# A decoder layer with routed experts: token rows split once and transposed by DMA, in place of TensorE transposes in every feed-forward tile

**Trace summary.** One profiled execution on the slowest core, in us unless ns is written; L12 is line 12 of the kernel. 1 busy time (PEld: TensorE's weight loads), 2 busy tenths in 40 slices (PEclk: granted clock), 3 DMA queues, 4 the chain that ended last, 5 costly groups with the idle time before them and its releaser, 6 DMA issues.

```text
span 828.7 us, 14914 instructions
## 1 busy us (share of the span) xinstructions
PE 710.5 (86%) x5058; PEld 398.9 (48%) x5059; DVE 475.1 (57%) x1031; ACT 341.8 (41%) x538; POOL 254.2 (31%) x326
## 2 busy tenths in 40 slices
PE   1858996898878987889777789988999999999992
PEld 1423443343344444344355556655666666666660
DVE  4966766589876989779878775443222322222220
ACT  4113655067244671466544363542333333333330
POOL 2001541335232451425400016860232223223222
PEclk9956999899989999999897599999999999999996
DMA  7242254413634244540663368995444544544432
GB/s 235 77 132 111 88 154 100 146 73 135 178 95 160 104 167 93 146 182 16 180 250 111 105 152 255 303 276 88 88 76 81 88 84 77 87 89 76 81 59 38
DMA packets 63475, 104.37 MB, mean 126 GB/s; under 512 B 12096, under 2 KB 23232, under 8 KB 63424
## 3 DMA queue, kind: packets, MB, share of 16 engines
q1 hardware_dynamic: 44192, 56.56, 22.1%
q0 software_dynamic: 14512, 35.99, 21.6%
q10 hardware_dynamic: 4720, 11.14, 4.4%
HBM read 49.65 MB, written 41.83 MB: 110 GB/s over the span
## 4 chain that ended last, share of the span: by engine, by line
PE 52%; DVE 26%; POOL 6%; issue 5%; ACT 4%; DMA 3%; SPq 3%; POOLq 0%; ACTq 0%; DVEq 0%
PE ps L1678 17%; PE ps L1699 10%; DVE W L1090 7%; PE ps L1585 5%; PE ps L1541 5%; POOL disp L687 4%; PE ps L1617 3%; PE ps L1519 3%; PE ps L1555 2%; SPq L478 2%; PE ps L1689 2%; DVE arena L1059 1%; DVE arena L1068 1%; DVE arena L1056 1%; DVE W L1177 1%
## 5 line engine op out<-in xcount | busy, mean ns | idle before, releaser
L1678 PE MATMUL ps<-W,arena 128*128 (+1 forms) x1320 | 207.7, 314 | 11.8 <-DVE arena L1276 9.0
L1678 PEld LDWEIGHTS ps<-W,arena 128*128 128x128 f16 x1320 | 129.0, 98 | 89.4 <-DVE arena L1276 9.8
L1363 DVE SCALAR_TENSOR_TENSOR arena<-ps,arena 128x352 f32<-128x352 f32 x55 | 28.8, 524 | 193.6 <-ACT arena L944 193.6
L1090 DVE TENSOR_REDUCE W<-ps 128x1 f32<-128x384 f32 (+3 forms) x176 | 106.2, 636 | 32.9 <-PE ps L1521 31.6
L1699 PE MATMUL ps<-W,arena 128*128 (+3 forms) x495 | 118.3, 383 | 2.3 <-ACT arena L1006 1.6
L797 ACT ACTIVATE W<-ps 128x1024 f32<-128x1024 f32 (+3 forms) x128 | 83.2, 705 | 46.0 <-PE ps L1555 45.2
L631 POOL TENSOR_SCALAR_AFFINE_SELECT W<-W 128x256 f32<-128x256 f32 x128 | 53.7, 426 | 133.1 <-ACT W L797 132.1
L1519 PE MATMUL ps<-arena,W 96*128 96x128 f16 (+3 forms) x256 | 72.7, 329 | 25.1 <-DVE W L1090 11.8
L1541 PE MATMUL ps<-W 128*32 128x128 f32 (+3 forms) x1024 | 83.5, 444 | 9.7 <-DVE arena L1104 5.5
L944 ACT ACTIVATE arena<-ps 128x352 f32<-128x352 f32 x55 | 25.5, 464 | 145.5 <-PE ps L1678 145.5
L1699 PEld LDWEIGHTS ps<-W,arena 128*128 128x128 f16 (+1 forms) x495 | 48.7, 98 | 50.9 <-issue 4.3
(11 more groups left out here) (168 smaller groups left out, 986.4 us busy)
## 6 DMA issues: line engine op xcount, KB each, us to landing
arena<-disp SPq DMA_DIRECT2D x39, 256.0 KB, 3.2
stage<-in_w ACTq DMA_DIRECT2D x10, 704.0 KB, 5.5
disp<-arena SPq DMA_DIRECT2D x6, 1032.0 KB, 4.5
W<-W SPq DMA_DIRECT2D x96, 64.0 KB, 2.0
stage<-in_w POOLq DMA_DIRECT2D x4, 1408.0 KB, 6.8
out<-arena SPq DMA_DIRECT2D x17, 256.0 KB, 2.2
W<-in_x SPq DMA_DIRECT2D x4, 1024.0 KB, 5.7
arena<-in_x SPq DMA_DIRECT2D x4, 1024.0 KB, 5.8
```

The lines of the kernel that those rows point to most:

```text
L1090: v.tensor_reduce(m[:, g, t, h:h + n], ps[:, 7 - i % 2, 0:n * w].rearrange("p (h w) -> p h w", h=n), AX.X, ALU.max).then_inc(m_ok, 1)
L1678: ins = pe.matmul(ps[:, 1 + 2 * k + g, 0:FF], left[:, k, c, :], w_cols(off, part * W1N + c * 2 * FF + g * FF, FF), start=(n == 0), stop=(n ...
```

**Starting point.**

| | before |
|---|---|
| median of 3 runs | 828.74 us (827.82 to 830.31) |
| profiled execution, its own time | 830.45 us |
| its span in the trace | 828.7 us |
| PE busy | 710.5 us (86%) |
| DVE / ACT / POOL busy | 475.1 / 341.8 / 254.2 us |
| mean DMA rate | 126 GB/s |

**Computes.**

```python
def reference(x, ctx, ...):                       # x (4, 512, 512), ctx (4, 512, 128)
    x = x + attention(layernorm(x))               # 16 heads, 4 key/value heads, rotary, causal
    x = x + cross(ctx, layernorm(x))              # 0.6 * sigmoid(si + sj) + 0.4 * layernorm(x)
    x = x + ffn(layernorm(x))
    return x

def ffn(h):                                       # 2048 tokens of 512, 8 experts, 352 hidden, top 2
    logits = h @ gate_w.T                         # float32
    topk_w, topk_idx = top_k(softmax(logits), 2)  # weights normalised to sum 1
    for w1e, w2e, cwe in experts:
        g, u = split(h @ w1e)
        moe += cwe[:, None] * (silu(g) * u @ w2e)
    shared = (silu(h @ sw1.T) * (h @ sw2.T)) @ sw3.T
    return moe + shared
```

**Modification.** Each row tile is split once into a high and a low float16 half, token by token, in place of its float32 words (`half_rows` on ACT, `low_rows` on DVE; eight of the sixteen tiles already during the last batch's attention). A row of `disp` thus holds 1024 float16 in place of 512 float32. A transposing DMA from SyncE's queue brings both halves, transposed, into one of four slots of `xT`: from SBUF for the router and the shared tiles, from `disp` for the routed tiles. PE's transposes of rows, their PSUM bank, and the copies and subtractions per tile go away. A PE step is now the activation transposes of tile i-1, the up products of tile i and the down products of tile i-1; the down products alternate between two PSUM banks. The router's products go from 12 matmuls of 8 columns per row tile to 8 of 16 columns, four row tiles are routed beside the first four shared tiles, and the weight pieces are dealt to the shared steps anew.

```diff
-ROUTER_UNITS = {3: 4, 7: 5, 11: 6, 15: 7}
-STEP_UNITS = {0: 3, 4: 8, 5: 9, 6: 10, 7: 11, 10: 12, 11: 13, 12: 14, 13: 15, 14: 16, 15: 17}
+STEP_UNITS = {3: (3, 4, 5), 7: (6, 7), 8: (8, 9), 9: (10, 11), 10: (12,), 11: (13,), 12: (14,), 13: (15,), 14: (16,),
+              15: (17,)}
+SLOTS = 4
+ROUTED0 = 2 * TT - NT
+DN_BANK = (6, 0)
...
+            def turn_rows(t):
+
+                sp.wait_ge(rlow_ok, t + 1)
+                sp.dma_start_transpose(xT[:, t % SLOTS, :, :], split_rows(t)[:, 0:2 * D]).then_inc(xt_in[t % SLOTS], 16)
...
+            for t in range(NT, TT):
+                sp.wait_ge(lg_ps, t - NT + 1)
+                turn_rows(t)
+                if t == NT + 1:
+                    store_x3(B - 1)
+            for t in range(NT, TT):
+                sp.wait_ge(*((lg_ps, t + TT - 2 * NT + 1) if t < 2 * NT else (up_ps, t - NT + 1)))
+                turn_rows(t)
+
+            def turn_routed(i, k):
+                sp.wait_ge(up_ps, i + (TT - NT + 1))
+                sp.dma_start_transpose(xT[:, k, :, :], dram_rows(disp16, i * P)[:, 0:2 * D]).then_inc(xt_in[k], 16)
...
+            def half_rows(t):
+
+                if t % NT == 0 and t < (B - 1) * NT:
+                    a.wait_ge(row_in[t // NT], 16)
+                if t >= (B - 1) * NT:
+                    a.wait_ge(h3_ok, t + 1)
+                a.activation(split_rows(t)[:, 0:D], whole_rows(t), ACT.Copy).then_inc(rhalf_ok, 1)
...
+            def low_rows(t):
+
+                v.wait_ge(rhalf_ok, t + 1)
+                v.tensor_tensor(split_rows(t)[:, D:2 * D], whole_rows(t), split_rows(t)[:, 0:D], ALU.subtract)\
+                    .then_inc(rlow_ok, 1)
...
-            def transpose_item(src, bank):
-                for c in range(KC):
-                    ins = pe.transpose(ps[:, bank, c * P:(c + 1) * P], src[:, c * P:(c + 1) * P], ident[:, :])
-                ins.then_inc(bt_ps, 1)
...
+            def logits(t):
+                n = 0
+                for part in (0, KC):
+                    for c in range(KC):
+                        ins = pe.matmul(ps[:, 7, 2 * NE * t:2 * NE * (t + 1)], xT[:, t % SLOTS, part + c, :], g_hl[:, c, :],
+                                        start=(n == 0), stop=(n == 2 * KC - 1))
+                        n += 1
+                ins.then_inc(lg_ps, 1)
...
-            for i in range(TT + 2):
-                if i < TT:
-                    up(0, i, i % 2, item_of(i))
+            for i in range(TT):
+                if i >= 1:
+                    transpose_act(i - 1, (i - 1) % 2)
+                item = i if i < NT else i + TT - NT
+                up(0, i, i % 2, i % SLOTS, 16 * (item // SLOTS + 1))
+                if i < NT:
+                    logits(i)
                 if i == NT - 1:
-                    router()
+                    for t in range(NT, TT):
+                        pe.wait_ge(xt_in[t % SLOTS], 16 * (t // SLOTS + 1))
+                        logits(t)
                 if i == NT:
                     count_experts()
-                if i + 1 < TT:
-                    transpose_shared(i + 1)
-                if 1 <= i <= TT:
-                    transpose_act(i - 1, (i - 1) % 2)
-                if i >= 2:
-                    down(0, i - 2, i % 2)
...
+                if i >= 1:
+                    down(0, i - 1, 1 - i % 2)
...
+            def step(i, k=None):
+                slot = i % SLOTS if static(i) else k
+                k = i % 2 if static(i) else k % 2
+                transpose_act(i + (TT - 1), 1 - k)
+                if static(i) and i == 0:
+                    pe.wait_ge(piece_lo, n_units)
+                    pe.wait_ge(table_ok, 1)
                 if not static(i) or i < RT:
-                    up(expert_of(i), i + TT, k, i + 2 * TT)
...
+                    count = 16 * ((i + ROUTED0) // SLOTS + 1) if static(i) else i * 4 + (4 * (ROUTED0 + SLOTS) - 4 * slot)
+                    up(expert_of(i), i + TT, k, slot, count)
+                down(0 if static(i) and i == 0 else expert_of(i - 1), i + (TT - 1), 1 - k)
```

More of the change, by code:

```diff
@@ L311, in decoder_kernel @@
         ch_rope = sem("ch_rope")
-        b_in = [sem(f"b_in{i}") for i in range(2)]
+        xt_in = [sem(f"xt_in{i}") for i in range(SLOTS)]
         y_out = [sem(f"y_out{i}") for i in range(2)]
-        bt_ps = sem("bt_ps")
-        bhi_ok = sem("bhi_ok")
-        blo_ok = sem("blo_ok")
+        rhalf_ok = sem("rhalf_ok")
+        rlow_ok = sem("rlow_ok")
         up_ps = sem("up_ps")
@@ L397, in decoder_kernel, with split_rows, whole_rows @@
         mw = takeb(2)
-        assert ub["o"] <= used["a"] - 2 * D - 2 * KC * NE
+        assert ub["o"] <= ARENA - 2 * KC * NE
         rows0 = 5 * (WN // 2)
-        rows = Wf[:, rows0:rows0 + (B - 1) * NT * DROW].rearrange("p (t d) -> p t d", t=(B - 1) * NT)
+        rows_w = Wf[:, rows0:rows0 + (B - 1) * NT * DROW]
+        rows = rows_w.rearrange("p (t d) -> p t d", t=(B - 1) * NT)
+        rows16 = rows_w.bitcast(F16).rearrange("p (t d) -> p t d", t=(B - 1) * NT)
+        raw = Wf[:, rows0 + (B - 1) * NT * DROW:rows0 + (B - 1) * NT * DROW + NT * D]\
+            .rearrange("p (t d) -> p t d", t=NT)
+        def split_rows(t):
+            return own16[:, t % NT, :] if t >= (B - 1) * NT else rows16[:, t, :]
+        def whole_rows(t):
+            return x3s[:, t % NT, :] if t >= (B - 1) * NT else raw[:, t % NT, :]
         def static(v):
@@ L411, in dram_rows, with pipeline @@
             return t_[base:base + n, :] if static(base) else t_[bass.ds(base, n), :]
[L413 to L425, removed]
+        def pipeline(eng, n, step):
+            loops = (n - 7) // 4
+            for i in range(4):
+                step(i)
+            with eng.Fori(0, loops) as j:
+                for i in range(4):
+                    step(j * 4 + (4 + i), i)
+            for i in range(4 + 4 * loops, n):
+                step(i)
         def batches(eng, stage_fn):
@@ L538, in batch @@
                             sp.wait_ge(qst_in[part], 16 * 3 * REP * B)
-                        for k in range(B - 2):
-                            load_rows(k)
+                        load_rows(0)
                 if has(b, -1):
@@ L543, in batch @@
                 load_xr(b)
+                if not has(b, 1):
+                    load_rows(1)
+                    for t in range(3):
+                        turn_rows(t)
                 if has(b, 2):
@@ L553, in _ @@
             batches(sp, batch)
[L556 to L560, removed]
+            sp.wait_ge(ri_ok, KVH * B)
+            turn_rows(3)
             sp.wait_ge(st_out, 16 * 2 * NT * (B - 1))
             load_rows(B - 2)
[L564 to L580, removed]
+            for t in range(NT, TT):
[5 more added lines that the diff above has]
+                sp.wait_ge(*((lg_ps, t + TT - 2 * NT + 1) if t < 2 * NT else (up_ps, t - NT + 1)))
+                turn_rows(t)
+            def turn_routed(i, k):
+                sp.wait_ge(up_ps, i + (TT - NT + 1))
+                sp.dma_start_transpose(xT[:, k, :, :], dram_rows(disp16, i * P)[:, 0:2 * D]).then_inc(xt_in[k], 16)
             for part, n in enumerate((NT, 2 * NT, NT)):
                 sp.wait_ge(sc_out[part], 32 * n)
-            for i in range(2):
-                load_routed(i, i)
+            turn_routed(0, 0)
             sp.dma_start(mt, disp.rearrange("(i p) d -> p i d", p=P)[:, :, D:DROW]).then_inc(mt_in, 16)
-            pipeline(sp, TT, RT, step)
+            for i in range(1, 4):
+                turn_routed(i, i)
+            with sp.Fori(0, RT // 4 - 1) as j:
+                for i in range(4):
+                    turn_routed(j * 4 + (4 + i), i)
+            for i in range(RT // 4 * 4, RT):
+                turn_routed(i, i % 4)
             for k in range(2):
@@ L827, in high_piece @@
                 if u == 9:
-                    a.wait_ge(h3_ok, NT * B)
+                    a.wait_ge(rlow_ok, TT)
                 if u == 12:
                     a.wait_ge(sc_out[0], 32 * NT)
+                    for k in range(SLOTS):
+                        a.wait_ge(xt_in[k], 16 * ((3 * NT + TT - NT) // SLOTS))
                 if u == 15:
@@ L887, in batch @@
                     divide_x(b + 1, 1)
+                else:
+                    half_rows(0)
+                    half_rows(1)
                 exps(b, 3, 2, 4)
@@ L893, in batch @@
                     high_rows(b + 1, 1)
+                else:
+                    half_rows(2)
+                    half_rows(3)
                 exps(b, 3, 4, 6)
@@ L903, in batch @@
                     rope(b + 1)
+                else:
+                    for t in range(NT, 2 * NT):
+                        half_rows(t)
                 copy_sj(b)
@@ L974, in _ @@
                         a.wait_ge(y_out[i % 2], 16 * ((i - 2) // 2))
-                    a.activation(yb[:, i % 2, :], ps[:, 6, :], ACT.Copy, scale=1.0 / WSCALE).then_inc(y_ok, 1)
```

(52 more changed lines are left out.)

213 lines of the change are left out of this document (48 added, 165 removed).

**Effect.** New time over old: 1.0044, so close to no change.

The changed kernel takes 833.29 us (median of 20 runs, 827.27 to 845.5); the kernel before, timed beside it, 829.16 us (20 runs, 827.38 to 831.21). The ratio is 1.0044 with a 95% interval of 1.0027 to 1.006: slower by some 3.6 us by the ratio, where 796 us was forecast. Medians in this document are of all runs of a kernel; the ratios leave out runs in a slower state, more than 1.5% above the kernel's fastest, of which the changed kernel had 4 of 20 and the kernel before none.

A forecast was written before the change was run, and what follows sets the result against it. The prediction took PE to bound the routed loop, with scatter and weight loads filling the DMA engines ahead of it. It summed 829 - 17 (loop) - 16 (way to the loop) = 796 us, range 780 to 832 us.

The forecast's parts named there:

- The loop: Routed loop, bound by PE: without four row transposes a tile falls from 6.29 to about 5.85 us, 17 us over 39 tiles.
- The way to the loop: Ahead of the routed loop: logits and scatter come earlier, but only about 16 us of that reach the first routed tile.
- The lists earlier: Before the loop: logits end some 10 us earlier; weight pieces leave DVE's list steps, so the scatter starts 15 to 25 us earlier.
- The rival: Routed loop: transposing DMA at six times the plain load, 8 us of DMA a tile, kernel near 875 us; one chance in four.

**Why the prediction was wrong.**

The forecast was 796 us, from 17 us off the routed loop and 16 us off the way to it. Measured: 833.3 us, against 829.2 us before. The loop gave nearly what was forecast; the way to it became 18.1 us longer instead of 16 us shorter. The main cause is four transposing DMAs that run beside the scatter of the rows to their experts, where the DMA engines were already full: with the same rows brought in another way, the stretch from the first scatter to the first routed tile is 10 to 13 us shorter.

- **The loop: right.** Four row transposes of 0.44 us leave PE in each of 39 tiles, and PE binds there; forecast 5.85 us a tile in place of 6.29 us and 17 us in all, measured 5.98 us a tile and 15.3 us from the first routed tile to the end (265.5 to 250.2 us). The 0.12 us a tile that were missing are PE's late read of a tile's expert: put ahead of the activation transposes, that read alone brought the tile to 5.86 us. Transposing is not in it, since with plain DMAs, which leave the rows untransposed, the tile stayed at 5.98 us.

- **The way to the loop: the step that failed.** "I let only about 16 us of that reach the first routed tile" had the wrong sign: the first routed tile came 18.1 us later (563.2 to 581.2 us). The forecast said itself that scatter and weight loads fill the DMA engines there, but it priced the transposing DMA in the loop alone and put it at nothing beside the scatter. All of the loss lies in the stretch from the first scatter to the first routed tile, 61.0 us before and 79.2 us after. With plain DMAs for the rows of the last twelve shared tiles (left untransposed, four of them beside the scatter) the stretch fell to 66.6 us and the kernel took 821.9 us; with PE turning the rows of the last eight, and nothing left out, 68.1 us and 821.7 us. In 16 traced kernels the stretch is 73 to 87 us in the seven that have these transposing DMAs beside the scatter, and 61 to 70 us in the nine that do not. While they are in flight, scatter, weight loads and stores land later (the scatter after 10.3 us, where it took 7.4 us beside plain DMAs in pieces of 256 bytes), and ACT stands behind the loads and the stores; the store that ends the wait took 15.84 us to land in place of 5.03 us before. Their own rows come late too: in three traces the last shared tile waits for a transposing DMA of 26 to 30 us. The second cause is that the change deals the weight pieces to later steps, which moves four more loads into that stretch: 4 to 9 us by three comparisons. Given to the kernel before, that alone lengthened the stretch from 61.0 to 69.7 us and the time by 6.5 us.

- **The lists earlier: half right.** The logits were to end some 10 us earlier and the scatter to start 15 to 25 us earlier. The logits ended 5 us earlier, since the router now waits for transposing DMAs of 3 to 4 us; with plain DMAs they ended at 455.7 us, 13.5 us earlier. The scatter started no earlier, as DVE now begins the lists only behind the gating of the next tile (473.7 us, with the logits done at 464.1 us). Formed one step earlier, they brought the first scatter to 488.4 us, but only 9 of these 14 us reached the first routed tile. Moving the weight pieces out of DVE's way, from which the forecast expected this, brought the scatter of the kernel before 6 us forward and lengthened its stretch by 8.7 us.

- **The rival: the right suspect in the wrong place.** The forecast asked whether transposing costs so much that the DMA engines bind the loop, and gave that one chance in four (its 875 us should be about 880 us: 796 us and 39 tiles of 8 us in place of 5.85 us). The price in the loop is 1.59 us of all engines in place of 1.0 us, far from the six times of that rival. The loop had room for it. The stretch with the scatter had none, and there the price is not the engines' own time on the rows (3.6 us more than for plain DMAs in 50 us) but the delay of everything that is in flight.

The Trainium skill, on the page Advanced Engine Details and Errata, section X-Bar Transpose (TRN2), states that transpose DMAs are as fast as regular ones. The runs here do not agree: SBUF to SBUF, 197 GB/s against 381 GB/s. The Trainium skill's page DMA: Bandwidth & Descriptors, section Latency and other measured facts, gives 261 GB/s, measured on one kernel, for a transpose with a middle dimension that is not contiguous, which is nearer; whether the transposes here are of that kind, no run shows.

What stays open is by which mechanism a transposing DMA holds up the others; shown is only that it is neither the size of its packets nor the engines' own time on them. Nor do the parts add up exactly. Taken off one after the other, plain DMAs in place of all transposing ones shorten the stretch by 12.0 us (to 67.2 us), and the weight pieces dealt to earlier steps on top of that by 4.0 us (to 63.2 us); 2.2 us more than in the kernel before are left, less than two traces of the same work differ by (3 us).

The fastest version (803.9 us, ratio to before 0.9711, 0.9683 to 0.9739) transposes by DMA for the router, the first eight shared tiles and the routed tiles, on PE for the last eight shared tiles, forms the lists a step earlier, splits the rows where ACT does not have to wait for them, and reads the expert early. With the weight pieces dealt to earlier steps as well it took 802.5 us, not to be told from it.

**What to carry to other kernels.**

Before work is moved to the DMA engines, look at how full they are in each stretch, not on the mean of the span: in the loop (58% to 64% busy with them) transposing DMAs cost no time, in a stretch that was full four of them cost 10 to 13 us. A saving on the engine that binds one stretch is worth what the chain of that stretch says, but the same change also acts in the stretches ahead, where another engine binds; sum both. When work is taken out of an in-order queue, look what then stands first in it: here the list work began 9.6 us after the logits, behind a gate that it did not need.

**What the runs showed of the hardware that was not expected.**

- Transposing DMAs of 128 x 1024 float16 from SBUF to SBUF ran at 197 GB/s in the time in which they kept the engines busy, plain ones at 381 GB/s; from DRAM they took 1.59 us of all engines per 256 KB beside an accumulating scatter, plain ones 1.0 us.
- In a full stretch they slow other queues: with four of them the scatter landed after a median 10.3 us, stores after 11.4 us and 704 KB weight loads after 12.8 us; with plain DMAs in pieces of 256 bytes in their place after 7.4, 8.0 and 8.6 us, though these pieces landed after 14.1 us themselves. The transposing DMAs themselves landed after 17.4 us there (27.7 us in a second trace), 4.1 us in the loop and 3.1 to 3.7 us in the router. The totals moved from 505 to 555 us were 282 and 321 GB/s.
- The read of a table entry on PE, directly ahead of the up products that use it and with 0.33 us of transposes in front, cost 0.12 us per tile; moved ahead of those transposes, it cost nothing (5.98 against 5.86 us).
